# Attention with 64-row score pairs, two packed planes and re-ordered weight loads in an eight-core transformer kernel

## The chip, the cores and the metric

One Trainium2 chip; the kernel runs on its 8 cores, each with an eighth of the batch and no exchange between them. The metric is device microseconds of the slowest core. Before the change the median of 3 runs is 280.0 us (278.31 to 280.73).

## What is computed

A residual stream x of 64 batch positions, 64 tokens of 256 features each, goes through two layers. A core has 8 positions, two of them to a tile of 128 tokens: 4 tiles.

```
x = x + tanh(g_xattn[0]) * attention(layernorm(x), ctx, ctx)      # 8 heads of 8 tokens, over 256 features
x = x + tanh(g_ffn[0])   * bitlinear_ffn(layernorm(x))            # 256 -> 1024 -> gelu -> 256, rounded activations, ternary w
x = x + tanh(g_xattn[1]) * scan_block(layernorm(x), ctx)          # a decayed sum of ctx, W_in, W_out, added, normed
x = x + tanh(g_ffn[1])   * lora_moe(layernorm(x))                 # W1, W3, W2 and top 2 of 8 experts' A1, B1, A3, B3, A2, B2
```

The attention is along features: for each position b and head h of 8 tokens, `qk[q, l] = sum_d q[d, q] k[d, l] / sqrt(8)` over 256 by 256, a softmax over l, and the product with the same head's values. So a core has 64 heads, each a 256x256 matrix of scores that contracts over 8 tokens only.

## The kernel before, in words

**Terms and packs.** For float32 accuracy the normed queries z and the context are each split into three bfloat16 terms (`split`, L139 to L146). All products of terms that matter for a head are made in one matmul by stacking them along the contraction: the terms are stored to DRAM (`store_parts`) and loaded back as a pack (`load_pack`, six loads of 128 KB a tile). Before, a pack has three planes of 128 partitions: one of queries, and one of keys for each of the two positions, with zeros in the other position's rows. Queries of position b sit in rows 64b to 64b + 49, 16 rows to a kind of term. Two more rows carry the negated row maximum in two terms, against rows of ones, so that the second pass gives scores less their maximum.

**Two passes.** The first pass (L502, banks `s1`) makes scores with queries as rows, and VectorE takes the negated maxima (L469), one instruction for two heads ("a pair", 32 in all). After the 16 heads of a tile GpSimd splits the maxima (`split_maxima`, L299, L301), TensorE turns them (`turn_maxima`, L517), ScalarE copies them (L367), and SyncE loads them into the pack (`load_maxima`, L211). The second pass (L497, three banks `s2` in a ring) makes turned scores, ScalarE exponentiates (L401, one a head), and `values` (L534) multiplies by the values beside ones, eight matmuls in four 32-column parts of the array. The first pass is LEAD = 27 heads ahead. The loop is `heads`: one `step` a head, with two matmuls of each pass interleaved.

**Orders.** Each engine's order is written out by hand. SyncE issues every DMA on one queue (`sync`): rows, w1, terms and packs by turns, blanks and values, w2 ahead of the fourth pack, then the weights. ScalarE's sum of w2's absolute values (`absolute_sum(1)`, L373) stands behind exponential 3. VectorE has `ternary_scale(0)` (L1334 to L1339) and `decayed` (L732 to L745) between maxima. GpSimd makes the high and low halves of the weights (L768, L763). After 40 heads the first two tiles (the first chunk) are normalized by `turn_dens`, `turn_nums`, `turn_factors` (L562, L568, L577), VectorE's `invert` and `add` (L425 to L439), and the first feed-forward (`turn_xq`, `up`, `hidden`, `second_product`) runs with the last 24 heads. Then follow the scan block, `turn_z` (L1620), `route`, the routing (`top_two`, L1259 to L1282), `spread`, and `experts_chunk` for each chunk of two tiles.

## Time and profile before

| | |
|---|---|
| median of 3 runs | 280.0 us (278.31 to 280.73) |
| profiled execution | 280.8 us, span 279.1 us on core 2 |
| spans of the cores | 271.6 to 279.1 us |
| mean granted clock, by core | 0.864 to 0.902 |
| TensorE matmuls | 201.7 us, 72% of the span |
| VectorE | 177.1 us, 63% |
| ScalarE | 101.2 us, 36% |
| GpSimd | 104.9 us, 38% |
| moved by DMA | 18.70 MB, mean 67 GB/s |

Busy time is a share of the whole span; each stage has its own limit, so it says little about what an edit in one stage is worth. The span and its rows are of one execution, whose own time is 1.7 us over its span. A row of the timeline has the start, the duration, the engine and line, what is written and read, how many instructions were merged, and the idle time before with what ended it.

### The profile page before, as it was taken

The numbers are of one execution on the slowest core, as the hardware profiler recorded it, in microseconds if no ns is written. First come the engines' busy times: TensorE is split into PE (matmuls) and PEld (weight loads), VectorE is DVE, ScalarE is ACT, GpSimd is POOL, SyncE is SP. The second block draws the span as 40 slices with busy tenths as digits, with TensorE's granted clock in tenths as the row PEclk, the third lists the DMA queues.
The fourth block names the chain that finished last, engine by engine and source line by source line (L and its number), as shares of the span: only waits on it lengthen the run. The fifth ranks groups of instructions, "written<-read, shape, count | busy, mean of one in ns | idle before, by whom it ended". The sixth has DMA issues, their size and how long they took to land. (4 is left out here: it accounts for less than half of the span.)

```text
span 279.1 us, 4262 instructions; the slowest of 8 cores (271.6 to 279.1 us)
## 1 busy us (share of the span) xinstructions
PE 201.7 (72%) x1562; PEld 137.9 (49%) x1562; DVE 177.1 (63%) x390; ACT 101.2 (36%) x197; POOL 104.9 (38%) x148
## 2 busy tenths in 40 slices
PE   0006526768999997287447189998895689999995
PEld 0003313333557442135235038996783548888884
DVE  5736975696664095636899955788878427255651
ACT  2130004553773462955712085341321132323400
POOL 3699006222506023171245601965443000456500
PEclk9999975795999897869856559999997957999999
DMA  5787989974043001503000000000000000000001
GB/s 116 252 115 151 257 121 341 193 220 154 2 159 148 2 2 39 177 0 134 0 1 0 0 2 0 2 1 2 1 0 2 0 38 2 0 2 1 4 0 38
DMA packets 10415, 18.70 MB, mean 67 GB/s; under 512 B 1737, under 2 KB 6666, under 8 KB 10138
## 3 DMA queue, kind: packets, MB, share of 16 engines
q1 hardware_dynamic: 10394, 18.43, 25.1%
q8 instruction: 12, 0.20, 0.3%
q14 instruction: 9, 0.07, 0.1%
HBM read 15.94 MB, written 2.42 MB: 66 GB/s over the span
## 5 line engine op out<-in xcount | busy, mean ns | idle before, releaser
L401 ACT ACTIVATE probs<-bank 128x512 f32<-128x512 f32 x64 | 36.7, 600 | 45.9 <-PE bank L497 45.7
L502 PE MATMUL bank<-pack 128*128 128x256 bf16 x128 | 32.0, 322 | 27.4 <-DMA pack<-parts_scratch 22.6
L469 DVE TENSOR_REDUCE neg_max<-bank 128x4 f32<-128x1024 f32 x32 | 37.9, 1220 | 21.6 <-PE bank L502 21.5
L497 PE MATMUL bank<-pack 128*128 128x256 bf16 x128 | 32.0, 311 | 12.1 <-DMA pack<-neg_rows 5.9
L1485 PE MATMUL bank<-first,halves 128*128 128x256 bf16 x336 | 39.0, 273 | 0.0
L1485 PEld LDWEIGHTS bank<-first,halves 128*128 128x128 bf16 x336 | 32.9, 98 | 3.9
L1485 PE MATMUL bank<-early,halves 128*128 128x256 bf16 x216 | 32.9, 312 | 1.1 <-DVE first L1088 1.0
L502 PEld LDWEIGHTS bank<-pack 128*128 128x128 bf16 x128 | 13.1, 111 | 34.1 <-DMA pack<-parts_scratch 23.5
L497 PEld LDWEIGHTS bank<-pack 128*128 128x128 bf16 x128 | 13.1, 110 | 29.6 <-issue 12.5
L1088 DVE TENSOR_TENSOR first<-first,bank 128x256 f32<-128x256 f32 x28 | 11.7, 419 | 25.1 <-ACT first L921 17.4
L1485 PEld LDWEIGHTS bank<-early,halves 128*128 128x128 bf16 x216 | 22.7, 111 | 9.4 <-DVE first L1088 2.8
L818 POOL TENSOR_TENSOR first<-first,early 128x256 f32<-128x256 f32 x14 | 11.9, 850 | 39.5 <-DVE first L1088 24.9
L921 ACT ACTIVATE first<-bank 128x256 f32<-128x256 f32 x28 | 10.7, 383 | 37.1 <-PE bank L1485 37.1
L534 PE MATMUL bank<-probs,values 128*32 128x256 f32 x256 | 22.5, 429 | 1.0 <-ACT rest_of L382 0.7
L1485 PE MATMUL bank<-first,probs 128*128 128x256 bf16 x168 | 18.7, 273 | 0.9 <-issue 0.9
L1485 PEld LDWEIGHTS bank<-first,probs 128*128 128x128 bf16 x168 | 16.4, 98 | 3.1 <-issue 1.2
L1485 PE MATMUL bank<-probs,first 128*128 128x256 bf16 x108 | 14.9, 302 | 3.6 <-DVE first L1132 3.6
L823 POOL TENSOR_TENSOR first<-first,early 128x256 f32<-128x256 f32 x14 | 11.7, 836 | 9.8 <-DVE first L1088 9.8
L1485 PEld LDWEIGHTS bank<-probs,first 128*128 128x128 bf16 x108 | 11.5, 108 | 6.3 <-DVE first L1132 3.9
L1096 DVE TENSOR_TENSOR first<-first 128x256 bf16<-128x256 f32 x14 | 12.3, 876 | 0.6 <-ACT first L930 0.6
L829 POOL TENSOR_TENSOR first<-first 128x256 f32<-128x256 f32 x14 | 11.2, 797 | 1.1
L534 PEld LDWEIGHTS bank<-probs,values 128*32 128x32 f32 x256 | 5.5, 113 | 9.1 <-issue 5.2
(191 smaller groups left out, 319.0 us busy)
## 6 DMA issues: line engine op xcount, KB each, us to landing
pack<-parts_scratch SPq DMA_DIRECT2D x24, 128.0 KB
first<-in_L_ffn_w_dram SPq DMA_DIRECT2D x2, 1024.0 KB, 8.5
first<-in_L_ffn_W_dram SPq DMA_DIRECT2D x2, 896.0 KB, 6.4
pack<-in_L_ffn_B_dram SPq DMA_DIRECT2D x2, 896.0 KB, 5.6
parts_scratch<-early SPq DMA_DIRECT2D x4, 384.0 KB, 6.3
rows<-in_rows_dram SPq DMA_DIRECT2D x4, 256.0 KB, 5.9
...
```

The costliest lines, as they stand in the source:

```text
L401: nc.scalar.activation(probs[:, i % PROBS, :, :].rearrange("p a q -> p (a q)"), s2[:, place_of_head[i] % 3, :], ACT.Exp, scale=SCALE).then ...
L469: nc.vector.tensor_reduce(neg_max[:, T % 2, :, h, :], s1[:, 2 * (n % 2):2 * (n % 2) + 2, :].rearrange("p b (m l) -> p b m l", m=2), AX.X, ...
L497: last = nc.tensor.matmul(s2[:, r % 3, k * D:(k + 1) * D], second[:, 1 + b2, k * P:(k + 1) * P], second[:, 0, :], start=True, stop=True)
L502: last = nc.tensor.matmul(s1[:, 2 * (n % 2) + b1, k * D:(k + 1) * D], first[:, 0, k * P:(k + 1) * P], first[:, 1 + b1, :], start=True, sto ...
L534: last = nc.tensor.matmul(pv[32 * j:32 * j + 32, u, :], vT[:, T % 2, a, b, h, :], probs[:, (4 * k + 2 * e + b) % PROBS, a, :], start=(g == ...
L818: nc.gpsimd.tensor_tensor(w0[:, f % 2, :], gated[:, o % 2, :], rw_rows[:, 0, :], ALU.mult).then_inc(sem("weighted"), 1)
L823: nc.gpsimd.tensor_tensor(w1[:, f % 2, :], gated[:, o % 2, :], rw_rows[:, 1, :], ALU.mult).then_inc(sem("weighted"), 1)
L829: nc.gpsimd.tensor_tensor(wc[:, f % 2, :], w0[:, f % 2, :], w1[:, f % 2, :], ALU.add).then_inc(sem("mixed"), 1)
L921: nc.scalar.activation(sil[:, o % 2, :], X[:, 2 * (f % 2), :], ACT.Silu).then_inc(sem("silu"), 1)
L1088: nc.vector.tensor_tensor(gated[:, o % 2, :], sil[:, o % 2, :], X[:, 2 * (f % 2) + 1, :], ALU.mult).then_inc(sem("gated"), 1)
L1096: nc.vector.tensor_tensor(gc_lo[:, f, :], wc[:, f % 2, :], gc_hi[:, f, :], ALU.subtract).then_inc(sem("gc_lo"), 1)
L1485: last = mm(out, lhs[a], rhs[b], start=start and i == k == 0, stop=stop and 3 * i + k == n - 1, skip_group_check=True)
```

## The change

Tokens are laid out by position, feature group and head (host side), so that a position owns 64 partitions. A pack has two planes, queries and keys; partition 8j + i holds term product i (TERMS) of row j, rows 6 and 7 of the first group of a position the maxima and the ones. A score contracts over the 64 partitions of its position, and a step makes a pair of heads, one of each position, in separate banks. LEAD is 12 pairs, MAXIMA_LEAD 4. Context and queries are stored apart, each term once. Clearing is done in one pass a tile, shared by VectorE, ScalarE (tiles 1 and 2) and GpSimd (tile 3); GpSimd writes the blanks around the values. split_maxima goes to VectorE; ternary_scale(1) goes to VectorE's loop over maxima; B1 and B3 have a place of their own, their halves and the low half of W3 are made by GpSimd within the attention. All weight loads are in SyncE's order between packs and maxima. All 32 pairs come ahead of turn_xq(0), and invert(1) and add(1) are in the first feed-forward.

```diff
-HIGH_POOL, HIGH_ACT = ("W1", "W3", "A1", "A3"), ("B1", "B3", "B2", "W2", "A2")
+HIGH_POOL, HIGH_ACT = ("W1", "W3", "A1", "A3", "B1", "B3"), ("B2", "W2", "A2")
...
-LEAD = 27
-MAXIMA_LEAD = 7
+PAIRS = HEADS_ALL // 2
+
+LEAD = 12
+MAXIMA_LEAD = 4
+
+TERMS = ((1, 3, 2), (2, 4, 2), (1, 4, 3), (2, 5, 3), (0, 5, 5), (1, 5, 4))
+SLOT = 8
+
+
+SPLITS = {"dve": ((1, 0), (0, 0), (1, 1), (0, 1), (1, 2)), "pool": ((0, 2), (1, 3), (0, 3))}
...
             def store_parts(T):
-                sp.wait_ge(sem("context_parts"), T + 1)
-                if T == 0:
-                    sp.wait_ge(sem("query_parts_dve"), 1)
-                else:
-                    sp.wait_ge(sem("query_parts_pool"), T)
-                done = sem(f"parts_out{T}")
-                sp.dma_start(parts_dram[T, 0:6].rearrange("t r l -> r t l"), parts[:, T, :, :]).then_inc(done, 16)
-                sp.dma_start(parts_dram[T, 6], parts[:, T, 5, :]).then_inc(done, 16)
+                for k in (1, 0):
+                    parts_ready(sp, k, T)
+                    sp.dma_start(parts_dram[T, 3 * k:3 * k + 3].rearrange("t r l -> r t l"), parts[:, T, 3 * k:3 * k + 3, :]
+                                 ).then_inc(sem(f"parts_out{T}"), 16)
 
 
             def load_pack(T):
-                s = T
                 sp.wait_ge(sem(f"parts_out{T}"), 32)
-                terms = parts_dram[T].rearrange("t (d b r) l -> b t d (r l)", d=DH, b=2)
-                for b in range(2):
-                    for at, first, apart in ((0, 1, 2), (16, 1, 3), (32, 0, 5)):
-                        src = bass.AP(terms.tensor, terms[b, first].offset,
-                                      [[2 * HEADS * D, 2 * DH], [apart * P * D, 2], [1, HEADS * D]])
-                        sp.dma_start(pack[64 * b + at:64 * b + at + 16, s, 0:2 + b:1 + b, :, :].rearrange("p k h l -> p k (h l)"),
-                                     src).then_inc(sem(f"pack_in{s}"), 16)
+                blanked(sp, T)
+                terms = parts_dram[T]
+                for at, (q, k, apart) in enumerate(TERMS):
+                    src = bass.AP(terms.tensor, terms[q].offset, [[HEADS * D, 2 * DH], [apart * P * D, 2], [1, HEADS * D]])
+                    sp.dma_start(pack[at:P:SLOT, T, :, :, :].rearrange("p k h l -> p k (h l)"), src
+                                 ).then_inc(sem(f"pack_in{T}"), 16)
...
             for T in range(1, TILES):
                 load_rows(T)
-            load("w1")
-            load_ones(0)
+            load_ones()
             store_parts(0)
             load_pack(0)
+            load("w1")
+            sp.dma_start(ident[:, :], t["ident_dram"]).then_inc(sem("ident_in"), 16)
             store_parts(1)
-            load_ones(1)
-            sp.dma_start(ident[:, :], t["ident_dram"]).then_inc(sem("ident_in"), 16)
             load_pack(1)
-            for u in range(2):
-                sp.dma_start(vT[:, u, :, :, :, :].rearrange("p a b h c -> p (a b h c)"), t["blank_dram"]
-                             ).then_inc(sem("vT_in"), 16)
+            load_values(0)
+            load_values(1)
             store_parts(2)
-            load_ones(2)
             load_pack(2)
             load_maxima(0)
-            load_values(0)
-            load("w2")
+            store_parts(3)
+            load_pack(3)
+            for n in ("w2", "W1", "W3"):
+                load(n)
+            sp.dma_start(t["perm"][:, :, :, :], t["perm_dram"]).then_inc(sem("perm_in"), 16)
             sp.dma_start(t["powers"][:, :, :], t["last_dram"]).then_inc(prep("in_last"), 16)
-            load_values(1)
-            store_parts(3)
-            load_ones(3)
-            sp.dma_start(t["perm"][:, :, :, :], t["perm_dram"]).then_inc(sem("perm_in"), 16)
+            load_maxima(1)
+            for n in ("A1", "A3", "B1", "B3", "B2"):
...
-            load_pack(3)
             sp.dma_start(t["bcol"][:, :], t["b_in_dram"]).then_inc(prep("in_linear"), 16)
             sp.dma_start(t["brow"][:, :], t["b_out_dram"]).then_inc(prep("in_linear"), 16)
-            load("W1")
-            load_maxima(1)
-            for n in ("W3", "A1", "A3"):
-                load(n)
+            load_maxima(2)
             for n in ("gamma", "beta"):
                 sp.dma_start(t[n][:, :], t[n + "_dram"]).then_inc(prep("in_last_layer"), 16)
             sp.dma_start(t["WgT"][:, :, :], t["Wg_dram"]).then_inc(prep("in_last_layer"), 16)
-            load_maxima(2)
+            sp.wait_ge(sem("s2_head"), PER_TILE)
+            load("W2")
+            load_maxima(3)
             sp.wait_ge(sem("s2_head"), 2 * PER_TILE)
-            for n in ("B1", "B3", "B2"):
-                load(n)
-            load_maxima(3)
+            load("A2")
...
-            def blank_queries(s):
-                planes = pack[:, s, 0:1 if s < 2 else 3, :, :]
-                nc.gpsimd.memset(planes.rearrange("p k h l -> p (k h l)").bitcast(F32), 0.0
-                                 ).then_inc(sem("queries_blank"), 1)
-
-            blank_queries(0)
+            nc.gpsimd.memset(plane_words(3), 0.0).then_inc(sem("pool_blank"), 1)
             for T in range(TILES):
                 rate(T)
-            for T in range(1, TILES):
-                split_queries(pool, T)
-                blank_queries(T)
+            split_queries(pool, 2)
+            split_context(pool, 3)
+            split_queries(pool, 3)
             pool.wait_ge(sem("ident_in"), 16)
             nc.gpsimd.tensor_scalar(identb[:, :], ident[:, :], 0.0, 1.0, ALU.add, ALU.mult).then_inc(sem("identb"), 1)
-            split_maxima(0)
+            blank_values()
             copy_values(0)
...
-            split_maxima(1)
-            t["high_half"](pool, "W1")
-            t["high_half"](pool, "W3")
+            for n in ("W1", "W3", "A1", "A3"):
+                t["high_half"](pool, n)
+            t["ternary"](pool, 0)
+            t["high_half"](pool, "B1")
+            t["low_half"](pool, nc.gpsimd, "W1")
             copy_values(2)
-            split_maxima(2)
-            t["ternary"](pool, 0)
-            t["high_half"](pool, "A1")
-            t["high_half"](pool, "A3")
-            split_maxima(3)
+            t["high_half"](pool, "B3")
+            t["low_half"](pool, nc.gpsimd, "W3")
+            t["ternary"](pool, 1)
             copy_values(3)
-            t["low_half"](pool, nc.gpsimd, "W1")
+            t["low_half"](pool, nc.gpsimd, "B1")
+            t["low_half"](pool, nc.gpsimd, "B3")
...
+            act.wait_ge(sem("nothing"), 1)
+            for T in (1, 2):
+                nc.scalar.copy(plane_words(T), nothing[:, :].to_broadcast([P, HEADS * D])).then_inc(sem("act_blank"), 1)
...
-            def blank_keys(s):
-                for b in range(2):
-                    nc.vector.memset(pack[:, s, 1 + b, :, :].rearrange("p h l -> p (h l)").bitcast(F32), 0.0
-                                     ).then_inc(sem("keys_blank"), 1)
-
+            nc.vector.memset(plane_words(0), 0.0).then_inc(sem("dve_blank"), 1)
             nc.vector.memset(t["ones"][:, :], 1.0).then_inc(prep("ones"), 1)
-            blank_keys(0)
             statistics(0)
             split_context(dve, 0)
+            split_queries(dve, 0)
             statistics(1)
-            split_queries(dve, 0)
+            split_context(dve, 1)
             statistics(2)
             statistics(3)
-            split_context(dve, 1)
-            blank_keys(1)
+            split_queries(dve, 1)
             split_context(dve, 2)
...
+            def split_maxima(T):
+                flat = neg_max[:, T % 2, :, :, :].rearrange("p b h m -> p b (h m)")
+                dve.wait_ge(sem("max_done"), HEADS * (T + 1))
+                at_least(dve, sem("neg_turned"), T)
+                nc.vector.tensor_copy(neg_parts[:, :, 0, :], flat).then_inc(sem("neg_parts"), 1)
+                dve.wait_ge(sem("neg_parts"), 2 * T + 1)
+                nc.vector.tensor_tensor(neg_parts[:, :, 1, :], flat, neg_parts[:, :, 0, :], ALU.subtract
+                                        ).then_inc(sem("neg_parts"), 1)
...
+            def scores(out, T, b, k, h, side):
+                rows = slice(64 * b, 64 * b + 64)
+                return nc.tensor.matmul(out, pack[rows, T, side, h, k * P:(k + 1) * P], pack[rows, T, 1 - side, h, :],
+                                        start=True, stop=True)
+
+
+            def step(n):
+                if n >= 0:
+                    T, at = divmod(n, HEADS)
                     if at == 0:
                         pe.wait_ge(sem(f"neg_in{T % 2}"), 32 * (T // 2 + 1))
-                    wait_for_place(pe, r)
-                for k in range(2):
-                    if i >= 0:
-                        last = nc.tensor.matmul(s2[:, r % 3, k * D:(k + 1) * D], second[:, 1 + b2, k * P:(k + 1) * P],
-                                                second[:, 0, :], start=True, stop=True)
-                        if k == 1:
-                            last.then_inc(sem("s2_head"), 1)
-                    if j < HEADS_ALL:
-                        last = nc.tensor.matmul(s1[:, 2 * (n % 2) + b1, k * D:(k + 1) * D],
-                                                first[:, 0, k * P:(k + 1) * P], first[:, 1 + b1, :], start=True, stop=True)
-                        if b1 == k == 1:
-                            last.then_inc(sem("s1_done"), 1)
+                    places = [place_of_head[2 * n + b] for b in range(2)]
+                    for r in places:
+                        wait_for_place(pe, r)
+                    for k in range(2):
+                        for b in range(2):
+                            last = scores(s2[:, places[b] % 3, k * D:(k + 1) * D], T, b, k, HORDER[at], 1)
+                            if k == 1:
+                                last.then_inc(sem("s2_head"), 1)
+                m = n + LEAD
+                if m < PAIRS:
+                    T, at = divmod(m, HEADS)
+                    if at == 0:
+                        pe.wait_ge(sem(f"pack_in{T}"), 16 * len(TERMS))
+                        if T == 0:
+                            pe.wait_ge(sem("ones_in"), 32)
+                    at_least(pe, sem("max_done"), m - 1)
+                    for k in range(2):
+                        for b in range(2):
+                            last = scores(s1[:, 2 * (m % 2) + b, k * D:(k + 1) * D], T, b, k, HORDER[at], 0)
+                    last.then_inc(sem("s1_done"), 1)
...
+            def pairs(start, end):
+                for n in range(start, end):
+                    if n < PAIRS:
+                        step(n)
+                    if (n + MAXIMA_LEAD) % HEADS == 0 and 0 <= (n + MAXIMA_LEAD) // HEADS < TILES:
+                        turn_maxima((n + MAXIMA_LEAD) // HEADS)
+                    k, a = divmod(n - 2, 2)
+                    if 0 <= k < FOURS:
+                        values(k, a)
...
-            token_chain(0, 0)
-            t["ternary"](pool, 1)
-            for part in range(1, CT + 1):
+            for part in range(CT + 1):
                 token_chain(0, part)
             second_norm(0)
-            t["low_half"](pool, nc.gpsimd, "W3")
             token_chain(0, CT + 1)
             rstd(0, "mv3", "rstd3", 4)
             rstd(0, "mv4", "rstd4", 5, shift=True)
             begin_rate(1)
             begin_rounded(1)
             gap_exponential(0)
-            t["low_half"](pool, nc.gpsimd, "B1")
-            t["low_half"](pool, nc.gpsimd, "B3")
...
-            exponentials(0, FIRST_HIDDEN)
+            exponentials(0, HEADS_ALL)
             act.wait_ge(att("v_copied"), TILES)
-            for j in range(CT):
-                hidden(0, j)
-            exponentials(FIRST_HIDDEN, HEADS_ALL)
+            hidden(0, 0)
             copy_pv(2 * TILES - 1)
-            split("B1", "B3", "B2", "W2", "A2")
+            hidden(0, 1)
+            split("B2", "W2", "A2")
...
-                ternary_scale(1)
-                for j in range(CT):
-                    hidden_scaled(0, j)
+                hidden_scaled(0, 0)
+                invert(1)
+                hidden_scaled(0, 1)
                 for j in range(CT):
                     hidden_turned(0, j)
+                add(1)
...
-                invert(1)
...
                 maxima(n)
-                if n == 11:
-                    split_context(dve, 3)
-                if n == 13:
+                if n % HEADS == HEADS - 1:
+                    split_maxima(n // HEADS)
+                if n == 12:
                     ternary_scale(0)
-                if n == 18:
+                if n == 17:
                     decayed(dve)
+                if n == 21:
+                    ternary_scale(1)
             first_chunk()
             experts_chunk(0, 1)
...
-            heads(-LEAD, FIRST_VALUES)
+            pairs(-LEAD, 20)
             turn_dens(0)
             position_sums()
-            heads(FIRST_VALUES, FIRST_VALUES + 2)
+            pairs(20, 21)
             turn_nums(0, 0)
-            heads(FIRST_VALUES + 2, FIRST_VALUES + 4)
+            pairs(21, 22)
             turn_nums(0, 1)
-            heads(FIRST_VALUES + 4, FIRST_VALUES + 5)
+            pairs(22, 23)
             turn_factors(0)
-            heads(FIRST_VALUES + 5, FIRST_VALUES + 7)
+            pairs(23, 24)
             sums_in()
-            heads(FIRST_VALUES + 7, FIRST_VALUES + 11)
+            pairs(24, 26)
             sums_out()
-            heads(FIRST_VALUES + 11, FIRST_UP)
+            pairs(26, 32)
             turn_xq(0)
             pe.wait_ge(prep("ternary"), 1)
             up(0, 0)
             up(0, 1)
-            heads(FIRST_UP, FIRST_UP + 4)
-            turn_hidden(0, 0)
-            heads(FIRST_UP + 4, FIRST_UP + 6)
-            turn_hidden(0, 1)
-            pe.wait_ge(prep("ternary"), 2)
-            heads(FIRST_UP + 6, FIRST_UP + 7)
-            second_product(0, 0)
-            heads(FIRST_UP + 7, FIRST_UP + 8)
-            second_product(0, 1)
-            heads(FIRST_UP + 8, HEADS_ALL + 13)
+            pairs(32, 34)
             turn_dens(1)
             turn_nums(1, 0)
             turn_nums(1, 1)
+            turn_hidden(0, 0)
             turn_factors(1)
+            turn_hidden(0, 1)
+            pe.wait_ge(prep("ternary"), 2)
+            second_product(0, 0)
+            second_product(0, 1)
             turn_z(0)
             route(0)
             low_ready("A1", "A3")
@@ -1803,11 +1806,11 @@
```

## Rows read from the trace of the kernel before

**Rows 1.** The page's costliest groups, columns as the page names them.

```profile
L401 ACT ACTIVATE probs<-bank 128x512 f32<-128x512 f32 x64 | 36.7, 600 | 45.9 <-PE bank L497 45.7
...
L534 PE MATMUL bank<-probs,values 128*32 128x256 f32 x256 | 22.5, 429 | 1.0 <-ACT rest_of L382 0.7
...
L469 DVE TENSOR_REDUCE neg_max<-bank 128x4 f32<-128x1024 f32 x32 | 37.9, 1220 | 21.6 <-PE bank L502 21.5
```

**Rows 2.** Timeline, start: start us, us, engine, operation, idle before and its releaser.

```profile
9.88 0.54 SPq L193 DMA_DIRECT2D parts_scratch<-early  x1
...
14.68 2.66 SPq L204 DMA_DIRECT2D pack<-parts_scratch  x6
...
22.65 1.89 PE L502 MATMUL bank<-pack 128*128 128x256 bf16 x8 [22.65 <-DMA pack<-parts_scratch]
...
35.32 2.65 SPq L204 DMA_DIRECT2D pack<-parts_scratch  x6
...
38.02 1.49 SPq L211 DMA_DIRECT2D pack<-neg_rows  x2
...
44.01 0.39 PE L497 MATMUL bank<-pack 128*128 128x256 bf16 x1 [5.92 <-DMA pack<-neg_rows]
```

**Rows 3.** Windows: stretch, busy us of each engine, clock, DMA share, GB/s.

```profile
20.00:22.00 2.00, 0.00 (x0) 0.00 (x0) 0.00 (x0) 0.00 (x0) 2.00 (x1) 1.00 1.00 140
...
44.00:46.00 2.00, 1.99 (x10) 1.40 (x11) 0.92 (x1) 0.88 (x2) 1.48 (x6) 0.50 0.95 385
```

**Rows 4.** Timeline of SyncE, ScalarE and VectorE within the heads.

```profile
40.00 0.47 SPq L178 DMA_DIRECT2D first<-in_L_ffn_w_dram  x1
...
46.60 1.60 DVE L1338 TENSOR_SCALAR first<-first,tmp 128x2048 f32<-128x2048 f32 x1
...
47.92 1.90 ACT L373 ACTIVATE h<-first 128x2048 bf16<-128x2048 f32 x1
...
58.05 0.11 DVE L732 MEMSET unit<- 128x64 f32 x1
...
62.22 0.17 DVE L745 TENSOR_SCALAR wide<-tmp 128x2 f32<-128x2 f32 x1
```

**Rows 5.** Timeline of TensorE: a cold pair of starts, then a warm stretch.

```profile
54.76 0.42 PE L497 MATMUL bank<-pack 128*128 128x256 bf16 x1
...
54.97 0.42 PE L502 MATMUL bank<-pack 128*128 128x256 bf16 x1
...
82.44 0.27 PE L497 MATMUL bank<-pack 128*128 128x256 bf16 x1
...
82.55 0.27 PE L502 MATMUL bank<-pack 128*128 128x256 bf16 x1
...
82.75 0.64 PE L534 MATMUL bank<-probs,values 128*32 128x256 f32 x8
```

**Rows 6.** Timeline: turn_dens, turn_factors, turn_xq, hidden, add and turn_z.

```profile
86.33 1.96 PE L562 MATMUL bank<-perm,rest_of 128*128 128x16 f32 x16
...
96.11 1.06 PE L577 MATMUL bank<-ident,early 128*128 128x128 f32 x8
...
105.87 0.40 PE L1610 MATMUL bank<-identb,xq 128*128 128x128 bf16 x4 [1.53 <-POOL xq L843]
...
112.57 1.11 ACT L962 ACTIVATE h<-bank,sm 128x1024 f32<-128x1024 f32 x1
...
141.26 0.69 DVE L439 TENSOR_TENSOR rows<-rows,early 128x512 f32<-128x512 f32 x1
...
142.78 1.12 PE L1620 MATMUL bank<-ident,d 128*128 128x128 f32 x4 [7.37 <-DVE d L1301]
```

**Rows 7.** Timeline, routing of the first chunk.

```profile
150.68 7.10 POOL L763 TENSOR_TENSOR halves<-pack,halves 128x1792 bf16<-128x1792 f32 x2
...
150.82 3.46 DVE L1070 TENSOR_SCALAR sm<-sm 128x2 f32<-128x2 f32 x1 [0.16 <-POOL sm L856]
...
158.67 0.39 PE L1641 MATMUL bank<-identb,gpack 128*32 128x128 bf16 x2 [6.81 <-DVE gpack L1282]
```

185 lines of the change are left out of this document (81 added, 104 removed).

## The prediction

> **What bounds the kernel now.** The page's groups come first: 64 exponentials of 0.60 us on ScalarE, 32 maxima of 1.22 us on VectorE, 256 values products on TensorE [rows 1]. None fills its stage, so I went through the timeline and took four stretches in which a different wait ends last.
>
> The start runs until the first second-pass score at 44.01 us. The splits' terms are stored at 9.88, the first pack is loaded from 14.68 and used at 22.65; the third is issued at 35.32, and TensorE then waits 5.92 us for the negated maxima, queued behind it [rows 2]. A pack takes 8.0 us (14.68 to 22.65) and 8.7 us (35.32 to 44.01). The windows show why: in 20 to 22 us the DMA engines are busy all the time and move 140 GB/s, in 44 to 46 us, where whole rows come in, 385 GB/s [rows 3]. The start is bound by the DMA queue.
>
> The heads run from 44.01 to 86.33, where turn_dens(0) begins [rows 6]. Warm, TensorE is the bound: scores start 0.11 us apart, and a block of eight values products holds 0.64 us [rows 5]; a pair is 8 scores and a block, about 1.55 us against 1.22 for its maximum and some 1.1 for its exponentials. Cold, scores start 0.21 us apart [rows 5], and a pair costs 3.0 us.
>
> The third stretch is the first chunk's norm between heads 40 to 53, up to turn_xq(0) at 105.87; the fourth its feed-forward with the last ten heads, until z is transposed at 142.78 [rows 6]. Then routing: GpSimd starts two low halves of 3.57 us each at 150.68, a VectorE operation on 2 elements takes 3.46 us beside the first, and TensorE gets the routing at 158.67 after 6.81 us idle [rows 7]. All behind that follows from it.
>
> **Part by part: the start.** The terms are complete earlier: VectorE no longer waits for the second tile's statistics ahead of the query split, so about 8.4 in place of 9.4. w1's 1 MB is behind the first pack, so the store lands about 3 us after its issue and not 4.3: the pack is issued at about 11.5. Clearing is 2 planes of 2048 words; two are put on ScalarE, idle until 6.10, and cost nothing as long as they end by then (a ScalarE pass over 2048 elements takes 1.90 [rows 4]; two and a table load just fit). A pack is still six loads of 128 KB. Its price: 8.0 to 8.7 us at most, if nothing changes; at least 5, if it ran at the 385 GB/s of rows 3 behind its issue time of 2.66 us. The one visible difference of the slow loads is that each writes 16 neighbouring partitions; now they write every eighth of 128, so I take 6.5, nearer the fast end. The queue between the packs changes too: w1 (1 MB, about 2.9 us at 350 GB/s) is now ahead of the second, the two 512 KB blanks are gone from ahead of the third, and 512 KB of values are there. By this: pack 0 at 11.5 to 18, pack 1 issued 22 and landed 28.5 (eight maxima at 1.16 end at 28.6), pack 2 issued 31, landed 37.5, maxima behind it at 38.5. First second-pass score: 38.5 for 44.01, **-5.5**. With 8.5 us a pack it is 43.
>
> The Trainium skill (SBUF — State Buffer, "Door 1: The DMA port swizzle") says that bits 4 to 2 and bit 6 of the partition pick one of 16 ports at 27.2 GB/s each. By that, 16 neighbours reach 4 ports (109 GB/s) and every eighth partition 8 (218 GB/s), so an estimate of 3.6 us of transfer in place of 7.2; the 140 GB/s of rows 3 is near its slow figure.
>
> **The heads.** Scores now contract over 64 rows, two positions side by side. That products on separate parts of the array overlap here is in the trace: a values product takes 429 ns in the mean [rows 1], yet eight end in 0.64 us [rows 5]. The price of a pair's 8 scores is 0.44 us if both rows of a pair run together, 0.88 if not (nothing below: the moving columns are the same); I take 0.44. A warm pair on TensorE is then 1.1 to 1.2, cold 2.2. So VectorE becomes the bound, at about 1.18 a maximum, and it is given more: ternary_scale(1), 2.9 us, comes over from the chunk, where it lay in a wait, and split_maxima from GpSimd (two short operations, 0.5 us, for three later tiles). ternary_scale(0) is 3.2 (two passes over 2048 words, the first 1.60, and two small operations), decayed 4.3 (58.05 to 62.4) [rows 4], and 20 maxima 23.6: sum 35.6 us.
>
> Two waits come on top. w2 was loaded at 40.00 and its absolute sum ran at 47.92 at once [rows 4]. Now w2 is behind load_pack(3), yet the sum still stands behind exponential 3 in ScalarE's order. With pack 2 landed at 37.5, pack 3 is issued at 38.5 and lands at 45, w2 at 48. ScalarE is there at about 41, and queued behind it are all exponentials; TensorE stops at the third pair, and VectorE, after maximum 14 and ternary_scale(0), waits 5.6 us. Cold pairs after three stops (this, decayed, ternary_scale(1)) add about 3.5. GpSimd's moved work (four low halves, two high ones) can hold VectorE's SBUF operations as in rows 7; zero to 3.6 each, I take 1.5 in all, since most of what it meets are maxima, and all 32 of those kept 1220 ns beside GpSimd's casts [rows 1]. Sum 46.5 for 42.3 us: **+4.2**.
>
> **Until turn_xq(0).** Here all remaining heads come ahead of it, not 14. turn_dens, sums, two turn_nums and turn_factors with three pairs between take 10.9 us, as before with five heads. Then nine pairs at 1.2 (ScalarE's pace) and sums_in, sums_out (2 more): 12.8. So 23.7 for 19.5: **+4.2**; xq, ready some 5 us earlier, waits for them.
>
> **The chunk.** hidden(0,0) started 6.7 us after turn_xq, behind up, exponentials and a table load; now 2.9, as only up is ahead: -3.8. turn_dens(1), turn_nums and add(1) now stand between its steps: add(1) is three passes of 0.69 [rows 6], 2.1 us ahead of y_out(0,0), on which second_product(0,1) waits, and 0.25 more is left of the wait for dens(1); so add_first ends 2.35 later. Where invert(1) and add(1) stood, 0.6 us each comes back, as GpSimd's rates were nearly done behind them. 3.8 - 2.35 + 1.2: **-2.7.**
>
> **Routing.** B1's and B3's low halves are gone from GpSimd here, as they follow ternary(1) in the attention, with their high halves. Without the two stalls the VectorE chain from 150.82 takes 1.5 us and not 7.8, and turning waits next for xqT, at 152.5: **-6.1**. This is covered if GpSimd finishes them by then, and it has over 20 us. Everything later is unchanged code and moves with it. 1.25 MB less is moved (blanks and one term stored twice); that is in the start.
>
> Sum: -5.5 + 4.2 + 4.2 - 2.7 - 6.1 = -5.9 us. The profiled execution took 280.8 (span 279.1, 1.7 around it), 0.8 above the median of 280.0. 280.8 - 5.9 = **275**.
>
> **Rivals.**
> - *Packs keep their pace* (0.22). For: the 4 KB pieces and the count of loads are the same. Against: rows 3. Each pack 8.5 us: first score 4.5 later, w2 behind pack 3 at 55, 3 us more of stall: 275 + 7.5 = 282.5. This one ends at or just over the bound of slower. The skill's port rule above stands against it.
> - *Row pairs run one after the other* (0.10), **slower than before**. For: each product needs its own weight load, and nothing here shows 64-row tiles. Place: every pair. TensorE then needs 1.55 warm, 3.0 cold, against VectorE's 1.2: 17 pairs at 0.35, 3.5 in the cold ones, 2 in the nine later: +9, 284. It decides once a pair's 8 scores take over 0.5 us.
> - *The clock stays at 1.2 GHz through the heads* (0.07), since TensorE is less busy. Against: while scores filled it, it rose again within 6 us of a stop. Price: 17 pairs at 1, less the 3.5 counted, and nine at 0.55: +18, 293.
> - *The w2 wait is short or covered, and GpSimd's work never meets VectorE* (0.11): -4 to -7, 270.
> - The forecast has 0.50.
>
> A rule of the Trainium skill speaks against the change: TensorEngine Tiling (Array Packing), "Key Properties", has a change of tiling mode drain the array. The rows show what it cost with full-height scores: the values block at 82.75 starts 0.20 us behind the last score, not 0.11 [rows 5]; the number of switches per head does not change, so by the rule and by the row the sum stays.
>
> **Numbers.** Range: the forecast's own is 270 to 280 (heads 3 either way, pack 5 to 7.5 us). Down to 268 for the good case, up to 286 for the first two rivals; outside are the clock and tails. This measurement can tell about 1% from no change, 277.2 to 282.8. Faster: 0.36 of the forecast, 0.11, 0.03 of the first rival: 0.50. Slower: 0.10, 0.07, 0.09 of the first rival's upper half: 0.26. Same: 0.24.
>
> **What would show it.** Pack: first load to first score under 7 us, DMA over 180 GB/s beside it. Pairs: two scores starting together, pairs of starts 0.11 apart. w2: ScalarE idle some 7 us before the second absolute sum, the releaser its DMA. VectorE: 35 us of work between first second-pass score and turn_dens(0). turn_xq(0): no wait for xq, at about 109. Routing: no VectorE operation over 1 us there. Wrong, if the first score comes after 42, if TensorE still sets the pair's pace, or if GpSimd's low halves run into the routing.

## The result, and the profile after

The changed kernel takes 283.07 us in the median of 10 runs (281.70 to 284.12), the kernel before beside it 279.97 (278.31 to 282.80, 10 runs): ratio 1.0116, 95% interval 1.0088 to 1.0143. It is slower by 1.2%; I had forecast 275, faster by 1.8%.

The profiled executions of the changed kernel (287.3 us) and of e14 below (273.4) were in a slow state, 4.2 and 4.5 us above their medians; in the first, core 7 (span 285.6) is not typical (the others 277.9 to 281.7). So stages are compared by the median of the eight cores of each kernel, each stage between the marks of [rows 2, 6, 7]; single rows are of the core named.

| stage (us) | forecast, core 2 | before | after | only SP's order changed (e5) | e13 | e14 |
|---|---|---|---|---|---|---|
| start, to the first second-pass score | 44.0 to 38.5 | 43.9 | 40.7 | 40.0 | 39.9 | 40.2 |
| heads, to turn_dens(0) | 42.3 to 46.5 | 40.6 | 49.4 | 42.8 | 35.5 | 33.8 |
| to turn_xq(0) | 19.5 to 23.7 | 21.1 | 25.6 | 25.6 | 25.6 | 26.3 |
| chunk, to z | 36.9 to 34.2 | 36.1 | 35.0 | 35.9 | 36.2 | 36.2 |
| routing | 15.9 to 9.8 | 15.9 | 9.5 | 10.0 | 9.7 | 9.6 |
| rest | unchanged | 120.2 | 119.6 | 119.7 | 119.6 | 119.7 |
| time of the kernel, median | 280.8 to 275 | 280.0 | 283.1 | 277.3 | 273.3 | 269.0 |

The heads took 8.8 us more by median, not 4.2 (over the cores 48.2 to 54.6 for 36.6 to 42.3). The start gave 3.2 of its 5.5 and the chunk 1.1 of its 2.7; the other stages went as forecast. Since the forecast was made on core 2, where the heads before were 42.3 and not 40.6, its 46.5 was missed by 2.9 and not by 4.6.

The costliest groups of the changed kernel's page answer to [rows 1]; "64x256" are the half-height scores:

```profile
L490 PE MATMUL bank<-pack 64*128 64x256 bf16 x256 | 28.2, 334 | 53.4 <-DMA pack<-parts_scratch 23.7
L470 DVE TENSOR_REDUCE neg_max<-bank 128x4 f32<-128x1024 f32 x32 | 37.6, 1219 | 24.1 <-PE bank L490 24.0
```

The maxima cost what they did. The timeline of the heads, core 7, against [rows 4 to 6] (the last row is of the routing):

```profile
46.64 0.57 SPq L204 DMA_DIRECT2D first<-in_L_ffn_w_dram  x1
...
53.04 1.91 ACT L378 ACTIVATE h<-first 128x2048 bf16<-128x2048 f32 x1 [8.59 <-DMA first<-in_L_ffn_w_dram]
...
55.67 1.03 PE L490 MATMUL bank<-pack 64*128 64x256 bf16 x8 [9.52 <-ACT probs L409]
...
56.74 1.22 DVE L470 TENSOR_REDUCE neg_max<-bank 128x4 f32<-128x1024 f32 x1 [7.97 <-PE bank L490]
...
59.67 0.61 PE L490 MATMUL bank<-pack 64*128 64x256 bf16 x8
...
69.17 2.55 DVE L1344 TENSOR_SCALAR first<-first,tmp 128x2048 f32<-128x2048 f32 x1
...
71.75 4.47 DVE L1345 TENSOR_SCALAR first<-first 128x2048 f32<-128x2048 f32 x1
...
77.51 0.61 PE L490 MATMUL bank<-pack 64*128 64x256 bf16 x4 [7.01 <-DVE neg_max L470]
...
78.23 3.56 POOL L775 TENSOR_TENSOR halves<-first,halves 128x1792 bf16<-128x1792 f32 x1
...
78.52 3.31 DVE L478 CAST neg_parts<-neg_max 128x32 bf16<-128x32 f32 x1
...
83.75 0.32 PE L530 MATMUL bank<-identb,neg_parts 128*64 128x128 bf16 x1 [5.64 <-DVE neg_parts L480]
...
95.92 1.93 PE L574 MATMUL bank<-perm,rest_of 128*128 128x16 f32 x16 [0.80 <-issue]
...
166.06 0.27 PE L1648 MATMUL bank<-identb,gpack 128*32 128x128 bf16 x2 [0.77 <-DVE gpack L1288]
```

To be seen: w2, issued behind the last pack, holds ScalarE 8.6 us, and through it TensorE 9.5 and VectorE 8.0. Then come w2's two clamps on VectorE, and a split of 32 elements a row that takes 3.31 us beside a low half of GpSimd; TensorE is idle 7.0 and 5.6 us behind them, and four scores then take 0.61 us, as long as eight at 59.67. From z to the routing at 166.06 it is 9.7 us.

The wait for w2 is the same on all cores (VectorE idle 8.0 to 8.8 us, TensorE 9.5 to 10.4), but what follows is core 7's own. On cores 0 to 3 both clamps take what they take alone, 1.28 and 1.23 us, and TensorE stands 2.5 us behind them and 3.5 to 3.7 behind the split. Core 0:

```profile
70.17 1.28 DVE L1344 TENSOR_SCALAR first<-first,tmp 128x2048 f32<-128x2048 f32 x1
71.50 1.23 DVE L1345 TENSOR_SCALAR first<-first 128x2048 f32<-128x2048 f32 x1
...
75.02 2.81 DVE L478 CAST neg_parts<-neg_max 128x32 bf16<-128x32 f32 x1
```

How much of the heads is work and how much is waiting shows in one window each, core 0 (stretch, length, then busy us of TensorE, its weight loads, VectorE, ScalarE, GpSimd, granted clock, DMA share, GB/s); after, and then e13, a kernel of the experiments below in which the waits behind w2's are gone and the clamps and low halves are out of the heads:

```profile
40.90:89.62 48.72, 30.46 (x309) 11.60 (x309) 34.66 (x45) 25.04 (x49) 23.22 (x15) 0.93 0.53 156
```

```profile
40.30:75.87 35.57, 27.80 (x309) 11.12 (x309) 29.45 (x41) 24.82 (x49) 6.88 (x7) 1.00 0.65 188
```

VectorE is busy 34.7 us of 48.7. My sum had 35.6 of work and 1.5 of stalls on it, 2.4 more than there was, but 9.1 us of idle time (5.6 and 3.5) where 14.1 were.

### The profile page after: what moved, and what is told of

The parts are those of the page before. It is cut to its first block and busy times, and to the rows that moved or that the text cites. A ratio compares the mean times of both kernels' runs of the same rounds, so it can differ in the third digit from the quotient of the medians.

```text
span 285.6 us, 4269 instructions; the slowest of 8 cores (277.9 to 285.6 us)
## 1 busy us (share of the span) xinstructions
PE 187.5 (66%) x1562; PEld 124.0 (43%) x1562; DVE 181.2 (63%) x395; ACT 97.6 (34%) x195; POOL 103.1 (36%) x143
## 5 line engine op out<-in xcount | busy, mean ns | idle before, releaser
L490 PE MATMUL bank<-pack 64*128 64x256 bf16 x256 | 28.2, 334 | 53.4 <-DMA pack<-parts_scratch 23.7
L470 DVE TENSOR_REDUCE neg_max<-bank 128x4 f32<-128x1024 f32 x32 | 37.6, 1219 | 24.1 <-PE bank L490 24.0
L409 ACT ACTIVATE probs<-bank 128x512 f32<-128x512 f32 x64 | 35.2, 599 | 39.7 <-PE bank L490 38.7
L490 PEld LDWEIGHTS bank<-pack 64*128 64x128 bf16 x256 | 10.6, 105 | 76.0 <-DMA pack<-parts_scratch 24.2
L547 PE MATMUL bank<-probs,values 128*32 128x256 f32 x256 | 23.3, 443 | 1.2 <-ACT rest_of L387 0.9
L928 ACT ACTIVATE first<-bank 128x256 f32<-128x256 f32 x28 | 10.7, 383 | 37.0 <-PE bank L1492 36.9
L780 POOL TENSOR_SCALAR halves<-first 128x1792 bf16<-128x1792 f32 (+1 forms) x4 | 4.6, 1150 | 25.7 <-DMA first<-in_L_ffn_W_dram 21.7
L1627 PE MATMUL bank<-ident,d 128*128 128x128 f32 x8 | 1.7, 354 | 14.7 <-DVE d L1307 14.7
L813 POOL TENSOR_SCALAR sm<-mv 128x2 f32<-128x2 f32 x8 | 2.7, 333 | 21.0 <-DVE mv L1084 20.8
```

The costliest lines, as they stand in the source:

```text
L409: nc.scalar.activation(probs[:, i % PROBS, :, :].rearrange("p a q -> p (a q)"), s2[:, place_of_head[i] % 3, :], ACT.Exp, scale=SCALE).then ...
L470: nc.vector.tensor_reduce(neg_max[:, T % 2, :, h, :], s1[:, 2 * (n % 2):2 * (n % 2) + 2, :].rearrange("p b (m l) -> p b m l", m=2), AX.X, ...
L490: return nc.tensor.matmul(out, pack[rows, T, side, h, k * P:(k + 1) * P], pack[rows, T, 1 - side, h, :], start=True, stop=True)
L547: last = nc.tensor.matmul(pv[32 * j:32 * j + 32, u, :], vT[:, T % 2, a, b, h, :], probs[:, (4 * k + 2 * e + b) % PROBS, a, :], start=(g == ...
L780: nc.gpsimd.tensor_scalar(t[n + "_hi"], nat[n][:, :, :], 0.0, 1.0, ALU.add, ALU.mult).then_inc(prep("high_pool"), 1)
L928: nc.scalar.activation(sil[:, o % 2, :], X[:, 2 * (f % 2), :], ACT.Silu).then_inc(sem("silu"), 1)
```

## Experiments

**What waits for loads.** First w2 alone is issued earlier (e1), then w2 and the small powers (e12), then the second maxima too (e5).

```diff
 load_maxima(0)
+load("w2")                                # e1, e12, e5
+sp.dma_start(t["powers"]...)              # e12, e5
 store_parts(3); load_pack(3)
-load("w2")
+sp.dma_start(t["perm"]...)                # e5
+load_maxima(1)                            # e5: ahead of W1 and W3
 load("W1"); load("W3")
```

> The changed kernel with one DMA moved: w2 is issued on SP right after the first maxima's load, ahead of the terms and pack of the last tile (in the changed kernel it is issued at 46.64 behind them, and ScalarE's absolute sum starts at 53.04 after 8.59 us idle). Theory W (the wait for w2 holds ScalarE, then TensorE 9.5 and VectorE 8.0 us, and nothing else would have held them): the stretch from the first second-pass score to turn_dens(0), 54.6 us in the changed kernel, shrinks by 5 to 8 us and the time with it, to 275 to 278 us (ratio to the kernel before 0.98 to 0.995). Theory G (VectorE's work and its stalls beside GpSimd bound the stretch, the wait is filled otherwise): VectorE only waits elsewhere, the stretch shrinks by less than 3 us and the time stays at 281 us or above (ratio above 1.003).

Measured: 287.3 us, ratio 1.024 (1.014 to 1.034): worse than the changed kernel. Both theories had missed. The timeline of core 4 names two waits that came instead:

```profile
47.31 1.91 ACT L379 ACTIVATE h<-first 128x2048 bf16<-128x2048 f32 x1 [3.16 <-DMA first<-in_L_ffn_w_dram]
...
54.75 0.81 SPq L264 DMA_DIRECT2D powers<-in_last_dram  x1
...
56.12 1.39 SPq L231 DMA_DIRECT2D pack<-neg_rows  x2
...
63.88 0.61 PE L491 MATMUL bank<-pack 64*128 64x256 bf16 x4 [4.33 <-DMA pack<-neg_rows]
...
64.29 0.61 DVE L756 TENSOR_TENSOR powers<-powers,decays 128x64 f32<-128x64 f32 x2 [5.55 <-DMA powers<-in_last_dram]
```

Two small loads, issued at 54.75 and 56.12 behind W1 and W3, are used at 64.29 and 63.88, 9.5 and 7.8 us after their issue. In the changed kernel the wait for w2 had covered them: on its core 7 the powers were issued at 48.95 and used at 63.36 without a wait, and the second maxima held TensorE 0.20 us. The windows of the same core show what follows (columns as above): the stop at 60 to 65 us is followed by a granted clock of 0.50, its lower level of 1.2 GHz, and so are the clamps (0.51).

```profile
60.00:65.00 5.00, 0.61 (x4) 0.13 (x4) 0.64 (x3) 0.47 (x1) 2.93 (x2) 0.65 0.99 288
65.00:70.00 5.00, 3.39 (x28) 0.97 (x28) 4.54 (x6) 1.70 (x4) 4.23 (x4) 0.50 1.00 351
75.00:80.00 5.00, 0.61 (x4) 0.16 (x4) 4.93 (x5) 0.00 (x0) 5.00 (x4) 0.51 0.01 3
```

> e1_w2_early (287.3 us) with only the small powers moved ahead of W1 and W3 as well; the second maxima stay behind them. In e1_w2_early VectorE waited 5.55 us for the powers in decayed and TensorE 4.33 us for the second maxima's rows at the same time. If VectorE's wait is what cost there: 279 to 281 us, most of the way to e5_small_first (277.3). If the maxima's wait holds as long by itself: 284 to 287 us, and only both together bring the 277.

> The changed kernel with only SP's order changed: w2 and the small powers go right behind the first maxima, perm behind the last tile's pack, and the load of the second maxima ahead of W1 and W3 instead of behind them. With w2 alone moved (e1_w2_early) the wait came back one step later: powers<-in_last, landed at 64.2 behind W1 and W3, held VectorE 5.55 us inside decayed, and the second maxima's rows held TensorE 4.33 us, after which the granted clock was 0.50. Theory S (every small load that the heads need is issued behind a large one, and each such wait becomes the next bound): both waits go, the stretch from the first second-pass score to turn_dens(0) falls from 48 to 55 us over the cores to 42 to 46, the time to 274 to 279 us (ratio to the kernel before 0.98 to 0.997). Theory C (the stretch is set by VectorE's work, its stalls beside GpSimd and a cold TensorE): as e1_w2_early, 281 us or above.

Measured: e12 281.9 (ratio 1.005, 1.002 to 1.008), heads 45.0; e5 277.3 (0.9915, 0.9864 to 0.9965), heads 42.8. Of the 10.0 us between e1 and e5, moving the powers brought 5.4 and moving the second maxima (with perm) 4.6. These are not the prices of two waits alone. The loads also shift GpSimd against VectorE: in the heads, the clamps and the splits ahead of the last took 7.8 us above their own time in e1 (median of the cores), 2.6 in e12, 3.1 in e5 and 3.0 in the changed kernel. With nothing but the order of DMAs on SP changed, the kernel is 5.7 us below the changed one and below the kernel before.

**GpSimd's halves and VectorE's clamps.** GpSimd makes two kinds of halves, high ones by rounding to bfloat16 and low ones by a subtraction. In e2 `low_half` of W1, W3 stands behind VectorE's `inverse` and B1, B3 behind `token_chain(0, 0)`; e3 is e1 with it, e6 is e5 with it; e7 is the changed kernel with the clamps back.

```diff
 t["ternary"](pool, 1); copy_values(3)
+pool.wait_ge(sem("inverse"), 2)           # e2, e3, e6
+t["low_half"](pool, nc.gpsimd, "W1"); t["low_half"](pool, nc.gpsimd, "W3")
...
-if n == 21: ternary_scale(1)              # e7: back behind x_turned(0)
```

> The changed kernel with GpSimd's four low halves moved out of the attention: W1 and W3 behind VectorE's inverse of the first denominators, B1 and B3 behind the first chunk's rounded xq; all still ahead of the routing. Theory G (beside these subtractions VectorE's own operations on SBUF wait: 2.55 + 4.47 us for the two clamps of w2, 3.31 + 1.83 for one split of maxima and 1.07 + 3.52 for another, some 12 us above their free durations): the clamps take under 1.6 us each and the splits under 0.3 each, the stretch of heads shrinks by 6 to 11 us, the stretch from z to the routing stays at 9.7, the time falls to 273 to 278 us (ratio 0.975 to 0.995). Theory W (the w2 wait and a cold TensorE make the stretch, VectorE's stalls lie in slack): the same shorter operations, but the stretch shrinks by under 3 us and the time stays above 280 us (ratio above 1.0).

> The changed kernel with both edits: w2 ahead of the last tile's pack, and the four low halves out of the heads. If the two causes add: stretch of heads 54.6 less 12 to 17 us, 38 to 42, time 267 to 273 us (ratio 0.955 to 0.975). If each hides the other (the same idle time counted twice): no better than the better one of the two alone, 275 us or above. If neither is the cause (a cold clock and the structure of paired heads make the stretch): above 280 us.

> e5_small_first with GpSimd's four low halves out of the attention as in e2_low_quiet. If the loads' waits are what hid the gain of the quiet GpSimd in e2_low_quiet (283.6 us): 3 to 6 us below e5_small_first, stretch 37 to 42, time 270 to 275 us (ratio 0.965 to 0.98). If GpSimd is no cause of its own: within 1.5 us of e5_small_first.

> The changed kernel with the scaling and clamping of w2 (VectorE) back in the first chunk, behind the transposed xq, and GpSimd's rounding of it behind the rounded xq, as in the kernel before; nothing else. In the changed kernel these two VectorE operations took 7.0 us in the heads (2.5 us without GpSimd's halves beside them) and a split of maxima stood behind them; TensorE was idle 7.0 and 5.6 us there and its clock fell to 0.50. Theory D (this block on VectorE with the cold TensorE after it is the largest part of the lost time): stretch 5 to 8 us shorter, later stages at most 2 us longer, time 276 to 279 us. Theory W (waits for loads bound the heads): under 2 us, 281 us or above.

Measured: e2 283.6 (1.014, 1.006 to 1.022), e3 281.0 (1.005, 1.001 to 1.008), e6 276.5 (0.989, 0.985 to 0.994), e7 281.5 (1.004, 1.000 to 1.007). My expectation for e2 fell, and the trace shows that the edit did only part of what it was for. Of the 6.8 to 7.7 us that clamps and splits of the changed kernel took above their own time (13.6 on core 7), 4.2 belong to the split of the last tile, which lies behind the last maximum and ahead of nothing that is late. e2 took these away. But ahead of the last maximum there were 3.0 us by median, and in e2 there were 3.3: the splits now met GpSimd's high halves and its rounding of w2. Core 1 of e2:

```profile
75.99 1.68 POOL L779 TENSOR_SCALAR halves<-spare 128x1792 bf16<-128x1792 f32 x1 [0.25 <-DMA spare<-in_L_ffn_B_dram]
76.03 1.68 DVE L477 CAST neg_parts<-neg_max 128x32 bf16<-128x32 f32 x1
77.64 1.90 POOL L787 TENSOR_SCALAR halves<-first 128x2048 bf16<-128x2048 f32 x1
77.74 1.83 DVE L479 TENSOR_TENSOR neg_parts<-neg_max,neg_parts 128x32 bf16<-128x32 f32 x1
```

The same holds for e6 against e5 (3.2 and 3.1): its 0.8 us are within the noise. So neither e2 nor e6 says what the stalls cost. e3 against e1 does: its stalls ahead of the last split are 1.4 us for 7.8, and it is 6.3 us faster, though both small loads still hold its engines. So stalls and load waits both made e1 slow. e7 is 1.6 us below the changed kernel.

**Following the loads to their end.** e8 is e5 with the clamps in the chunk, low W1, W3, B1 behind `inverse` and B3 behind xq. Each next one takes away a wait that an earlier trace showed.

```diff
-load("B1"); load("B3"); load("B2")        # e9: moved
 load_maxima(2)
+load("B1"); load("B3"); load("B2")
...
+load("w2")                                # e10: from behind load_maxima(0)
 store_parts(2); load_pack(2)
...
+copy_values(2)                            # e13 (GpSimd, on e9)
 t["high_half"](pool, "B1")
-copy_values(2)
...
-if i == 3: absolute_sum(1)                # e14 (ScalarE, on e13)
+if i == 7: absolute_sum(1)
```

> All three: SP's order of e5_small_first, w2's scaling back in the first chunk, and the low halves of W1, W3 and B1 behind VectorE's inverse, B3 behind the rounded xq. If loads, VectorE's added work and the stalls beside GpSimd were the three terms that I sized too small, the stretch of heads is 34 to 38 us (32 pairs at VectorE's 1.22 to 1.3 us less those done before it, 4 us of decay, splits) and the time 266 to 271 us (ratio 0.95 to 0.97). If the structure of paired heads (12 pairs of lead, both passes on TensorE) bounds them: above 275 us.

> e8_all_three with B1, B3 and B2 loaded behind the third maxima instead of ahead of them. In e8_all_three the heads took 36.9 to 38.4 us on three cores and 42.4 to 44.3 on five; on core 5 the third maxima (issued at 68.6, behind 64.5 us of weights issued) held TensorE 6.15 us until 77.4, on core 6 only 2.02. Theory S (the small loads behind large ones, once more): the slow cores come down to the fast ones, the stretch is 36 to 39 on all, and the slowest core and the time fall by 4 to 6 us, to 271 to 273 (ratio 0.965 to 0.975). Rival (the five cores are slow from a cold clock, and the wait only shows it): within 1.5 us of 277.

> e9_third_maxima_first with w2 issued before the terms of the third tile are stored, where SP waits and the DMA engines are idle, instead of behind the first maxima. In e8_all_three ScalarE still waited 1.35 to 3.08 us for w2, and storing the last tile's terms behind it took SP 2.82 us instead of 0.96. If the transfer fits into the idle time: both go, the stretch is another 2 to 3 us shorter, 268 to 271 us. If it pushes the third pack and the first maxima back: the first second-pass score comes 1 to 4 us later than 40 us and the gain is eaten, 272 to 275 us.

Measured: e8 277.0 (0.991, 0.987 to 0.994), e9 278.5 (0.990, 0.986 to 0.995; profiled spans 265.5 to 276.8), e10 278.9 (0.996, 0.993 to 1.000). None of the three did what I expected, 266 to 275 us. In e8 the stalls are gone (0.2 us), but the third maxima still held TensorE, 2.0 to 6.7 us over the cores, as this row of the timeline of core 5 shows:

```profile
77.40 1.03 PE L487 MATMUL bank<-pack 64*128 64x256 bf16 x8 [6.15 <-DMA pack<-neg_rows]
```

In e9 that is 0.65 us, and yet e9 is no faster than e8. On core 7 GpSimd, standing at B1's load before it copies the values of the third tile, holds TensorE in its place (1.7 to 5.0 us over the cores), and turning the denominators takes 3.56 us for the 1.93 of the changed kernel:

```profile
73.54 0.61 PE L489 MATMUL bank<-pack 64*128 64x256 bf16 x8 [0.65 <-DMA pack<-neg_rows]
...
78.02 1.68 POOL L779 TENSOR_SCALAR halves<-spare 128x1792 bf16<-128x1792 f32 x1 [7.35 <-DMA spare<-in_L_ffn_B_dram]
...
80.27 0.71 PE L546 MATMUL bank<-probs,values 128*32 128x256 f32 x8 [3.81 <-POOL values L326]
...
83.32 3.56 PE L573 MATMUL bank<-perm,rest_of 128*128 128x16 f32 x16 [0.36 <-issue]
```

In e10 w2 is earlier, and the third pack with the first maxima later: the start is 44.1 us and not 39.9, which eats the shorter heads (38.3 for 39.6).

> e9_third_maxima_first with GpSimd copying the values of the third tile before it waits for B1 instead of after. In e9_third_maxima_first the third maxima no longer held TensorE (0.65 us), but the values did: TensorE 3.81 us behind GpSimd, which stood at B1's load from 68.8 to 78.0; after it the granted clock was 0.50 to 0.57 and turning the denominators took 3.56 us for 1.93. Theory S (a queue behind a bulk load): that wait goes, the stretch of heads is 36 to 38 us on all cores and the stretch after it 25.5 for 27.5, time 270 to 273 us (ratio to the kernel before 0.963 to 0.975). Rival (another wait takes its place once more, or the clock falls by itself): 275 us or above.

> e13_values_first with ScalarE's absolute sum of w2 behind the eighth exponential instead of the fourth, so that the load of w2 has some 4 us more. ScalarE waited 1.4 to 3.1 us for it, TensorE 2.3 to 4.0 us with it. If nothing else is late there: 1.5 to 3 us below e13_values_first. If the second maxima's turn, which needs the sum, then holds TensorE instead: within 1 us.

Measured: e13 273.3 (0.975, 0.971 to 0.979), heads 35.5; e14 269.0 (0.962, 0.957 to 0.966), heads 33.8. I had expected 1.5 to 3 us from e14, and it brought 4.3. The chain of waits ends here: no wait for a load in e14's heads is over 2 us. e14 is 3.8% below the kernel before, but it is more than the changed kernel with other loads: the clamps and low halves are out of its heads too. In the window of e13 above VectorE fills 29.5 of 35.6 us and is the busiest engine, and maxima stand back to back in it (six in 6.87 us from 58.17): this fits a pair bound by its maximum, as I had said.

**What VectorE's extra work costs without that cover.** e15 has the loads of e13 and its early copy of values, but clamps and low halves in the heads as in the changed kernel; e16 puts only low W1 and W3 back into e13, e17 only the clamps (with GpSimd's rounding of w2).

> The changed kernel with waits for loads removed as in e13_values_first (SP's order, the third maxima ahead of B1, B3 and B2, GpSimd's copy of values ahead of B1), but w2's scaling by VectorE and the low halves by GpSimd still in the heads. It prices the stalls beside GpSimd and VectorE's added work once no load covers them. Theory G (they cost 6 to 9 us, hidden in e5_small_first by the waits for loads): 276 to 281 us, 5 us or more above e13_values_first. Theory W (VectorE has slack for them): within 2 us of e13_values_first.

> e13_values_first (273.3 us) with GpSimd's low halves of W1 and W3, 7.1 us, back in the heads; w2's scaling by VectorE stays in the first chunk. It parts the 6.4 us between e15_loads_only and e13_values_first. If what costs is GpSimd's subtraction holding VectorE's split of the third maxima (3.51 us for 0.19 in e15_loads_only, TensorE idle 4.66): 3 to 4 us above e13_values_first. If a split is only held when w2's scaling has brought VectorE and GpSimd into step: under 1.5 us.

> e13_values_first with VectorE's scaling of w2 and GpSimd's rounding of it back in the heads; the low halves stay out, so beside the scaling run GpSimd's high halves alone. In e15_loads_only the two operations took 2.51 and 2.58 us for 1.25 each and TensorE was idle 5.08, clock 0.50 after it. If the scaling is the larger part (its own 2.5 us, the stall and the cold TensorE behind it): 3 to 5 us above e13_values_first. If it is hidden under the second pass: under 1.5 us.

Measured: e15 279.7 (0.9975, 0.9945 to 1.0005), 6.4 above e13, heads 43.5; e16 277.1 (0.991, 0.988 to 0.995), 3.9 above, heads 38.1; e17 276.7 (0.991, 0.988 to 0.995), 3.4 above, heads 41.5. e15's timeline on core 4:

```profile
64.31 2.51 DVE L1345 TENSOR_SCALAR first<-first,tmp 128x2048 f32<-128x2048 f32 x1
...
66.86 2.58 DVE L1346 TENSOR_SCALAR first<-first 128x2048 f32<-128x2048 f32 x1
...
70.71 0.61 PE L491 MATMUL bank<-pack 64*128 64x256 bf16 x4 [5.08 <-DVE neg_max L471]
...
72.32 7.10 POOL L776 TENSOR_TENSOR halves<-first,halves 128x1792 bf16<-128x1792 f32 x2
...
72.42 3.51 DVE L481 TENSOR_TENSOR neg_parts<-neg_max,neg_parts 128x32 bf16<-128x32 f32 x1
...
75.99 0.31 PE L531 MATMUL bank<-identb,neg_parts 128*64 128x128 bf16 x1 [4.66 <-DVE neg_parts L481]
```

Alone low W1 and W3 cost 3.9 us and the clamps 3.4, all of them together 6.4. e15 is also slower than e5 (277.3), whose order of loads it only carries further: its stalls ahead of the last split are 5.0 us, those of e5 3.1. For e16 the reason was not the one I expected. On its slowest core 1 the splits were hardly held; the values stood behind GpSimd's subtractions (1.4 to 1.9 us on six other cores):

```profile
66.08 0.39 DVE L478 CAST neg_parts<-neg_max 128x32 bf16<-128x32 f32 x1
...
71.56 7.12 POOL L775 TENSOR_TENSOR halves<-first,halves 128x1792 bf16<-128x1792 f32 x2
...
79.24 1.08 PE L547 MATMUL bank<-probs,values 128*32 128x256 f32 x8 [4.28 <-POOL values L326]
```

**Row pairs and the pack's rows.** e4 swaps the two loops around a pair's scores; e11 lets each load write neighbouring rows, so that its scores are sums of other products.

```diff
-for k in range(2):
-    for b in range(2):
+for b in range(2):
+    for k in range(2):
...
-sp.dma_start(pack[at:P:SLOT, T, ...], src)
+sp.dma_start(pack[START[at]:START[at] + 16, T, ...], src)   # START = (8, 24, 40, 72, 88, 104)
```

> The changed kernel with the matmuls of a pair in another order: both halves of batch 0 (rows 0 to 63), then both of batch 1 (rows 64 to 127), in both passes; nothing is left out. In the changed kernel the two row groups alternate and eight matmuls take 0.61 us at full clock. If row groups that alternate run side by side: here only the middle two of four can overlap, a pair's four take 0.35 to 0.45 us for 0.31, 0.05 to 0.15 us more for each of 64 steps, hidden under VectorE's 1.22 us per pair: time within 1% of the changed kernel's 283 (ratio to the kernel before 1.005 to 1.02). If the alternation made the cold TensorE the bound of the heads or its order is what makes it slow: a change of over 2 us either way.

> The changed kernel with each of the six pack loads of a tile writing 16 neighbouring partitions (8, 24, 40, 72, 88, 104 and on) instead of every eighth; the terms then stand in other rows, so that the scores are sums of other products and the values that come out are not the reference's. It weighs what made a pack 7.0 to 7.8 us for 8.0 to 8.7 before. Theory P (rows of one load spread over the engines' ports): with neighbouring rows the DMA share goes to 1.0 at 130 to 150 GB/s and a pack takes 8 us or more, the first second-pass score comes at 43 to 45 us. Theory I (the number and the issue time of the loads set it, 0.61 us each when spread): neighbouring rows issue in 0.44 us each, 2.7 us for six, and a pack takes 6 us, first second-pass score at 37 to 39 us.

Measured: e4 283.8 (1.017, 1.007 to 1.027), not told apart from the changed kernel; its scores take 344 ns in the mean for 334, so the order within a pair made no difference that could be seen. e11 283.4 in one run, heads 48.3. Windows while a pack loads, core 7 (columns as above), e11 and then the changed kernel:

```profile
14.00:16.00 2.00, 0.00 (x0) 0.00 (x0) 1.00 (x3) 0.44 (x1) 1.75 (x4) 1.00 1.06 131
37.00:39.00 2.00, 0.00 (x0) 0.00 (x0) 0.00 (x0) 0.00 (x0) 0.00 (x0) 1.00 0.99 145
```

```profile
14.00:16.00 2.00, 0.00 (x0) 0.00 (x0) 1.10 (x3) 0.53 (x1) 1.75 (x4) 1.00 1.05 193
37.00:39.00 2.00, 0.00 (x0) 0.00 (x0) 0.37 (x1) 0.00 (x0) 0.00 (x0) 1.00 0.81 211
```

The windows hold some other loads too (w1 is issued at 13.95 and 15.09, the first maxima at 36.76 and 38.03). Both theories are half right. From its first issue to its use the first pack takes 7.8 us with neighbouring rows (median of the cores), 6.6 when spread, 7.9 before. But six spread loads occupy SP for 3.6 to 3.8 us and not 2.65, so the third pack is issued 0.9 us later (33.9 for 33.0), and the first second-pass score moves only from 40.9 to 40.7.

## Why the prediction was wrong

- **Start, -5.5: little over half.** It came 3.2 earlier. The price of a pack was right (6.6 for 6.5), and e11 shows that it comes from the step to every eighth row. What failed is when packs are issued: the second at 23.7 and not 22, the third at 33.9 and not 31, some 0.9 of it by the longer issue, which I left at 2.66. By the Trainium skill (SBUF — State Buffer, "Door 1: The DMA port swizzle") spread rows reach more ports. The rows agree in the direction (131 to 145 GB/s for neighbours, 193 to 211 spread), but the rate for neighbours is above the estimate of 109, and the pack came 1.2 us sooner, not the estimated 3.6.
- **Heads, +4.2: the step that failed.** By median +8.8. The row pairs kept pace (eight scores in 0.61, with a block 1.2 us a pair), and VectorE's work and stalls together were 34.7 us for 37.1. The mis-sized terms are the idle ones, 14.1 us for 9.1. The first is the wait for w2, found where I put it, but 8.0 to 8.8 us of VectorE's time for 5.6: I let the last pack be issued at 38.5, and it was issued at 42.3 (median), as its terms are stored only behind the first maxima (39.45 on core 7) and the pack waits for them; w2 was issued at 46.0 and its sum ran at 52 to 53.6, not 48. The second is the rest of the idle time, 5.8 us (core 0) for the 3.5 of cold pairs. The term for the stalls, 1.5, was 3.0 ahead of the last split. What these cost in the changed kernel itself no run shows apart; once no load covered them, clamps and low halves cost 6.4 us (e15 to e13). My sum has a slip as well: 35.6, 5.6, 3.5 and 1.5 are 46.2 and not 46.5.
- **What no term held:** behind the wait for w2 lay four more of the same kind (powers, second maxima, third maxima, values behind B1), which came out as those ahead of them were taken away. They did not add to the changed kernel's time, but they kept it from falling. Moving weights into the gaps between packs and maxima put large loads ahead of small ones that the heads need; I had looked at one of them. Taking away only the visible one made it worse (e1), there together with longer stalls beside GpSimd.
- **Until turn_xq(0), +4.2: right** (+4.5), and in line with the reason given, heads that come ahead of it: xq's turn has no idle time before it now, 1.53 us in [rows 6], and the stage stays at 24.6 to 27.5 in the experiments. **Chunk, -2.7: too large**, 1.1 by median. **Routing, -6.1: right** (5.8 to 6.4 over the cores, 6.4 by median).
- **Rivals.** Packs do not keep their pace; row pairs do not run in turn at full cost (the terms of that rival, 17 pairs at 0.35, 3.5 and 2, are 11.5 and not 9). The clock is partly there: it falls to 0.50 after the later stops, but rises again. "GpSimd's work never meets VectorE" is wrong. The forecast's 275 with what the medians show more, 4.6 for the heads, 2.3 for the start and 1.6 for the chunk, is 283.5, and 283.1 were measured; that it comes so near is in part luck, as the medians of the stages add up to 2.0 us more than before and the time rose by 3.1. Of the cases for slower only the first, slow packs, had a longer wait for w2, and for another reason.

The page "SBUF — State Buffer", "Who interferes with whom", of the Trainium skill bears on the stalls: by it a reduction never contends with GpSimd, a cast, a clamp or an operation on two SBUF inputs can. The rows agree: all 32 maxima keep 1219 ns in the mean, and a split of 32 elements a row takes up to 3.5 us.
